# Loading the first key and query stacks from SyncE, the first scores in the other buffer, an early Exp, and another order of work on TensorE in the latent attention

### Which function is being tuned?

```python
x = x + xattn(layernorm(x), ctx)        # x: 2 x 256 x 256, ctx: 2 x 4096 x 256
x = x + latent_attn(layernorm(x))       # low-rank q and kv, rotary part, causal mask, 16 heads
x = x + experts(layernorm(x))           # softmax router, one of 8 experts of 256 -> 1024 -> 256
# xattn: softmax(q k^T / 4) v per head, k = ctx Wk^T + bk, v = ctx Wv^T + bv, then Wo
```

### Which lines change?

SyncE's queue takes over the store of the query parts and the loads of the first stacks (groups 0 and 1 of the keys, 0 to 2 of the queries), each placed behind the store of a set chunk; GpSimd issues none of them any more. The first unit's scores go to score_b instead of score_a, so that all units have their buffers swapped, and they are issued before TensorE waits for the last values to be copied. A one-column Exp stands at ScalarE's start, behind the square root. In the latent attention, TensorE's round u had scores u+2, transposes u+1, values u; it now has scores u+2, transposes u, values u-1.

```diff
@@ scores' buffers
+        unit_banks = (score_b, score_a)
+        scores = [score[:, :, :].rearrange("p h n -> p (h n)") for score in unit_banks]
@@ gpsimd
-            eng.wait_ge(s_qs, 1)
-            for g in range(2):
-                for b in range(B):
...
-            eng.wait_ge(s_qst, 16 * 2 * B)
-            load_queries(eng, 0, s_q_first[0])
-            for q in range(QUARTERS):
-
-                for s in range(2):
-                    eng.wait_ge(s_ks[s], 2 * 16 * (HALF // (2 * QUARTERS)) * (q + 1))
-                load_keys(eng, 0, q, s_kq_first[0][q])
-                if q == 0:
-                    load_queries(eng, 1, s_q_first[1])
-
-            for q in range(QUARTERS):
-                load_keys(eng, 1, q, s_kq_first[1][q])
-            load_queries(eng, 2, s_q_first[2])
@@ sync
+            def store_queries():
+
+                sp.wait_ge(s_qs, 1)
...
+            def first_queries(i):
+
+                sp.wait_ge(s_qst, 16 * 2 * B)
+                load_queries(sp, i, s_q[i])
+
+            def first_keys(i, q):
+
+                for s in range(2):
+                    sp.wait_ge(s_ks[s], 2 * 16 * (HALF // (2 * QUARTERS)) * (q + 1))
+                load_keys(sp, i, q, s_kq[i][q])
+
             for n in range(NCHUNK):
                 if n + CTX_BUFS < NCHUNK:
...
+                if n == 1:
+                    first_keys(0, 0)
+                    store_queries()
+                if n in (2, 5, 14):
+                    first_queries((2, 5, 14).index(n))
+                if n in (4, 6, 8):
+                    first_keys(0, n // 2 - 1)
+                if n in (9, 10, 12, 13):
+                    first_keys(1, (9, 10, 12, 13).index(n))
@@ scalar
+            act.wait_ge(s_sd, 1)
+            act.activation(warm[:, 0:1], sd[:, 0, 1:2], ACT.Exp)
@@ tensor, end of the head
             pe.wait_ge(s_kf, NCHUNK * KT)
+            unit_scores(0, 0)
+
             pe.wait_ge(s_vr, NCHUNK)
-            for u in range(2):
-                unit_scores(0, u)
+            unit_scores(0, 1)
@@ tensor, latent attention
             unit_scores(0)
             unit_scores(1)
-            unit_transposes(0)
             for u in range(NU):
                 if u + 2 < NU:
                     unit_scores(u + 2)
-                if u + 1 < NU:
-                    unit_transposes(u + 1)
+                unit_transposes(u)
                 if u >= 2 and u % 2 == 1:
                     spread_sums(u // 2 - 1)
-                unit_values(u)
+                if u >= 1:
+                    unit_values(u - 1)
                 if u == NU - 2:
 
                     project_rows(0)
+            unit_values(NU - 1)
             spread_sums(NU // 2 - 1)
```

More of the change, by code:

```diff
@@ L125, in cross_attention @@
         recip = sb("recip", [P, 2, HG])
+        warm = sb("warm", [P, 1])
         o = xn[:].rearrange("p a c -> p (a c)").rearrange("p (q g j d) -> p q g j d", q=2, g=NG, j=HG)
@@ L139, in cross_attention @@
         q_banks = [score_b[:, 2 * k:2 * k + 2, :].rearrange("p a n -> p (a n)") for k in range(KT)]
-        scores = [score_a[:, :, :].rearrange("p h n -> p (h n)"), score_b[:, :, :].rearrange("p h n -> p (h n)")]
+        unit_banks = (score_b, score_a)
+        scores = [score[:, :, :].rearrange("p h n -> p (h n)") for score in unit_banks]
         s_x = sem("x_in")
@@ L167, in cross_attention @@
         s_kq = [[sem(f"key_stack_in_{i}_{q}") for q in range(QUARTERS)] for i in range(2)]
-        s_kq_first = [[sem(f"first_key_stack_in_{i}_{q}") for q in range(QUARTERS)] for i in range(2)]
         s_q = [sem(f"query_stack_in_{i}") for i in range(QBUFS)]
-        s_q_first = [sem(f"first_query_stack_in_{i}") for i in range(QBUFS)]
         s_sc = sem("scores_ready")
@@ L310, in _ @@
             load_ctx(2)
+            def store_queries():
+                sp.wait_ge(s_qs, 1)
+                for g in range(2):
+                    for b in range(B):
+                        i = b * GROUPS + g * KT
+                        dst = q_parts[i:i + KT, :, :, :]
+                        sp.dma_start(dst.rearrange("k (a d) j n -> (d j) (k a) n", d=D),
+                                     q3[g * R:(g + 1) * R, :, :, b * NQ:(b + 1) * NQ].rearrange("p k a n -> p (k a) n")).then_inc(s_qst, 16)
+            def first_queries(i):
[5 more added lines that the diff above has]
+                load_keys(sp, i, q, s_kq[i][q])
             for n in range(NCHUNK):
@@ L555, in max_job @@
                 if m % GJOBS == 0:
-                    pe.wait_ge(s_q_first[i] if i < QBUFS else s_q[i % QBUFS], 16 * QUERY_LOADS * max(1, i // QBUFS))
+                    pe.wait_ge(s_q[i % QBUFS], 16 * QUERY_LOADS * (i // QBUFS + 1))
                 if m % (GJOBS // QUARTERS) == 0:
                     q = m % GJOBS // (GJOBS // QUARTERS)
-                    pe.wait_ge(s_kq_first[i][q] if i < 2 else s_kq[i % 2][q], 16 * KEY_LOADS * max(1, i // 2))
+                    pe.wait_ge(s_kq[i % 2][q], 16 * KEY_LOADS * (i // 2 + 1))
                 wait_past(pe, s_jd, job_before(job))
@@ L656, in unit_scores @@
                 n = i * UNITS + u
-                score = (score_a, score_b)[u % 2]
+                score = unit_banks[u % 2]
                 if u == 0 and i > 0:
```

### What did one profiled run look like?

One profiled execution on the slowest core, in us unless ns is written; L12 is line 12 of the kernel. 1 busy time (PEld: TensorE's weight loads), 2 busy tenths in 40 slices (PEclk: granted clock), 3 DMA queues, 4 the chain that ended last, 5 costly groups with the idle time before them and its releaser, 6 DMA issues. The chain is left out here.

```text
span 734.3 us, 15749 instructions
## 1 busy us (share of the span) xinstructions
PE 657.0 (89%) x6372; PEld 408.0 (56%) x6372; DVE 475.6 (65%) x816; ACT 384.7 (52%) x540; POOL 75.7 (10%) x129
## 2 busy tenths in 40 slices
PE   6969996999999999999999999996989886299993
PEld 4644553454555555555555555444576555299992
DVE  4737995986999999999999997004533756110001
ACT  2332332347777776777767777980175651032320
POOL 2181191000000000000000000002410000200002
PEclk9988999898999999999999999997886998599997
DMA  6695698436334442334334400003950000664502
GB/s 219 160 260 127 187 231 239 115 87 158 81 73 77 96 92 56 87 88 97 75 69 89 85 4 2 2 2 90 350 174 2 1 1 1 207 239 150 185 22 72
DMA packets 55171, 79.86 MB, mean 109 GB/s; under 512 B 8440, under 2 KB 38648, under 8 KB 55096
## 3 DMA queue, kind: packets, MB, share of 16 engines
q1 hardware_dynamic: 50880, 70.04, 34.8%
q0 software_dynamic: 4224, 8.85, 5.2%
HBM read 61.57 MB, written 17.30 MB: 107 GB/s over the span
## 5 line engine op out<-in xcount | busy, mean ns | idle before, releaser
L435 DVE TENSOR_REDUCE wq<-bank 128x1 f32<-128x512 f32 x464 | 289.6, 683 | 22.1 <-PE bank L564 21.4
L389 ACT ACTIVATE probs<-score_a 128x1024 f32<-128x1024 f32 x128 | 131.1, 1025 | 74.6 <-PE score_a L668 74.3
L676 PE MATMUL bank<-probs,values 128*17 128x256 f32 x2048 | 136.6, 384 | 0.0
L389 ACT ACTIVATE probs<-score_b 128x1024 f32<-128x1024 f32 x128 | 130.3, 1018 | 1.1 <-PE score_b L668 1.1
L564 PE MATMUL bank<-kst,qst 64*128 64x512 bf16 x336 | 98.8, 390 | 8.5 <-DMA kst<-k_parts 6.5
L676 PEld LDWEIGHTS bank<-probs,values 128*17 128x17 f32 x2048 | 47.7, 97 | 53.9 <-issue 28.1
L668 PE MATMUL score_b<-qst,kst 64*128 64x256 bf16 (+1 forms) x768 | 74.7, 271 | 0.5
L607 PE MATMUL bank<-probs,wk 128*128 128x512 f32 x128 | 65.6, 646 | 5.7 <-DMA bk<-in_L_xattn_bk 5.7
L668 PE MATMUL score_a<-qst,kst 34*128 34x256 bf16 (+1 forms) x768 | 60.8, 273 | 3.6 <-ACT probs L389 1.8
L618 PE MATMUL score_a<-wv,probs 128*128 128x256 f32 x256 | 61.6, 387 | 0.0
L1460 ACT ACTIVATE hT<-h_bank,b 128x128 f32<-128x128 f32 x88 | 23.9, 383 | 70.7 <-PE h_bank L1520 70.7
(11 more groups left out here) (199 smaller groups left out, 753.7 us busy)
## 6 DMA issues: line engine op xcount, KB each, us to landing
w<-in_L_ffn_W SPq DMA_DIRECT2D x19, 1024.0 KB, 6.4
k_parts<-parts SPq DMA_DIRECT2D x32, 384.0 KB, 4.8
kst<-k_parts SPq DMA_DIRECT2D x48, 192.0 KB, 3.3
probs<-in_ctx SPq DMA_DIRECT2D x16, 512.0 KB, 5.1
kst<-k_parts SPq DMA_DIRECT2D x48, 128.0 KB, 3.7
kst<-k_parts POOLq DMA_DIRECT2D x16, 192.0 KB, 6.0
kst<-k_parts SPq DMA_DIRECT2D x48, 64.0 KB, 3.5
kst<-k_parts POOLq DMA_DIRECT2D x16, 128.0 KB, 7.1
```

Of the source, the lines that this page charges most:

```text
L389: act.activation(probs[r][:].rearrange("p h n -> p (h n)"), scores[u % 2], ACT.Exp).then_inc(s_ex, 1)
L435: v.reduce_max(maxes[:, k, c:c + 1], job_bank(job), AXX).then_inc(s_jd, 1)
L676: mm = pe.matmul(acc[32 * j:32 * j + D + 1, :], values[:, i // GROUPS * UNITS + u, i % GROUPS * HG + j, :], probs[u % len(probs)][:, j, :] ...
```

### How fast was the old version?

| What | Before |
|---|---|
| median of three runs | 728.73 us |
| profiled execution, its own time | 735.99 us |
| its span | 734.3 us |
| TensorE busy | 657.0 us (89%) |
| VectorE busy | 475.6 us (65%) |
| ScalarE busy | 384.7 us (52%) |
| mean granted TensorE clock | 0.936 |

### Faster or slower?

The kernel now needs 3.3% less time.

| | Before | After |
|---|---|---|
| median of five runs | 730.77 us (726.24 to 735.28) | 707.53 us (700.83 to 710.19) |
| ratio | | 0.9666, 95% interval 0.9617 to 0.9715 |
| profiled execution, its span | 734.3 us | 699.0 us |
| mean granted clock in it | 0.936 | 0.97 |

The kernel is 3.3% faster. The two profiled executions differ by 35.3 us and not by 23.2 as the medians do, because the one after is the fastest of its five, and the one before (735.99 us) is above all five of its own. So the stages are compared first as the traces have them, and the part of the clock is taken out further down. A stage ends where its first or last instruction of a named kind starts.

A forecast was written before the change was run, and what follows sets the result against it. TensorE was taken to set the pace of the whole kernel. Chunk 11, chunk 5, the body's start and the latent attention summed to 8 + 2 + 2.5 + 6 = 18.5 us, so 710 us from 728.7, range 702 to 719.

The forecast's parts named there:

- Chunk 11: In the head: ScalarE's 8.1 us wait for a part store goes once the loads are spread over the chunks; 8 us won.
- Chunk 5: In the head: TensorE's 6.5 us wait for the first stacks shrinks only in part; 2 us won.
- The delay of chunk 3's store: In the head: the store of chunk 3 queues behind SyncE's 18 loads in a row, at about 0.5 us each.
- The body's start: Exp table load of 1.28 us leaves the path and first scores skip waiting for the values' copy; 2.5 us together.
- The body kept its pace: In the body: TensorE is 98.8% busy, so swapped buffers change nothing there.
- The latent attention: TensorE's own work, 5.3 us a pair, becomes the bound instead of 6.53; 6 of 9.6 us counted over eight pairs.
- The way to a slower kernel: In the head: SyncE's longer queue delays 11 chunks by 2 to 3 us each, about 735 us; slower given 0.03.

### Why was the prediction right, and where its terms were off?

I predicted 710 us, in a range of 702 to 719, and measured were 707.53 us. The two main causes are those it named, but both were sized too small. TensorE's new order in the latent attention cuts a pair of units from 6.53 to 5.35 us and the whole stage by 13 us; with this order alone the kernel took 721.75 us against 732.57 before. Placing the first loads in the head one group a chunk, with the first key quarter in front, removed two stalls and shortened the head by 12 to 14 us in the traces; with the loads moved to SyncE alone the kernel took 723.98 us against the same 732.57, and with the same order and chunks on GpSimd's queue 720.53 against 731.23.

That the time came out within 2.5 us is in part luck. I counted 18.5 us won. The same terms come to 26.4 us in the traces, as two were too small by 12 us together and two effects took back 4. But the medians differ by 23.2 only, and the 728.7 us that I started from lay 2 below the median of five; both brought the time back towards the forecast.

- **Chunk 11: 8 us expected, 7.8 measured.** I took as gone a wait of ScalarE for a part store, put down to the burst of 42 loads on GpSimd's queue. The step from store to store went from 18.1 to 10.35 us. In two more traces with the old loads the step was 17.2 and 16.4, so 6 to 8 us is the fair size. The reason was the burst and not the queue. With the loads left on GpSimd and only the second stack's spread, SyncE's part stores in that stretch landed in 5.5 us where they had taken 11.9, and the step was 10.5 us. With the loads on SyncE in a burst the kernel took 732.02 us, as much as before the change (731.23 beside it). The Trainium skill says, on the page "DMA: Bandwidth & Descriptors" under "Issuing engines are not separate DMA queues", that transfers started by different engines share the same 16 DMA engines and interleave there. By that rule a burst on one engine's queue can slow the other's transfers, and the traces agree with their 11.9 and 5.5 us.
- **Chunk 5: 2 us expected, 7 measured.** This was the step that failed in the head. TensorE's wait for the first stacks was 6.5 us. I thought that SyncE would issue 18 loads in a row behind the query parts' store, so that the stacks would come hardly earlier. In fact six of them, the key quarter, go ahead of that store, and only the 12 query loads stand behind it. The first max job started at 48.25 us and not at 54.76, and chunk 5's store went out 6.95 us earlier. What I had missed is the order: the key quarter was loaded last on GpSimd and now goes first, while the query parts are still being split. With that order on GpSimd's queue the wait fell from 6.5 to 2.9 us and chunk 5's store went out at 63.64, 3.2 us earlier than before; on SyncE the wait was 0.33 and the store went out at 59.93. So the queue has a share too: the 16 KB query loads landed in 1.7 us from SyncE and in 3.4 from GpSimd. How large the share is stays open, as in that trace the input also arrived 2.9 us later. The delay of chunk 3's store that I had feared is there (47.50 where it was 41.70), but TensorE was busy 11.75 of 12 us from 48 to 60 us.
- **Given back: not expected.** The loads now come just in time, and TensorE waits twice for a key quarter, 3.7 us together. The two stalls were worth 7.0 and 7.8 us, 14.7 together, and chunk 11's store goes out 11.8 us earlier (118.89 against 130.70); the two steps between part stores that hold these waits grew by 1.1 and 2.1 us (from 9.7 to 10.7 and from 8.5 to 10.6).
- **The body's start: 2.5 us expected, 1.5 measured.** The Exp's table load was to leave the path, and the first scores were no longer to wait for the copy of the values. The gap from the last copy of values to the first Exp went from 3.16 to 1.62 us. The table load of 1.28 us left the path; the earlier scores gave 0.26, as the first Exp then waits 0.60 us for VectorE's last split of keys. The page "ScalarE: Activation LUTs" of the Trainium skill puts a switch of tables, under "What ACT_TABLE_LOAD costs", at 1.28 us for the load and 1.38 for a drain. The trace agrees with the first and shows nothing of the second on this path: the first Exp followed the load at once, 165.30 to 166.60. The body kept its pace, as expected: 324.2 us with this part alone, 325.0 before.
- **The latent attention: 6 us expected, 13 measured.** The mechanism was the one I gave (the scores stood behind transposes and values although their buffer was free, and VectorE's wait for them fell from 1.85 to 0.55 us), and the bound was, too: 5.35 us a pair against the 5.3 of TensorE's work. TensorE's transposes had waited for ScalarE, with the next scores behind them, and TensorE was busy 5.4 us of a pair's 6.53. In the new order it waits for no other engine and is busy 10.0 of 10 us. The term that was mis-sized is the cut from the 9.6 us worked out to 6, for which I gave no reason: 9.4 us came, the end of the stage gained 2.4 us besides, and the first pairs the rest.
- **The way to a slower kernel**, SyncE's longer queue holding back context loads and stores, is real, but not at this spacing. It came about only when 42 loads stood in a row in that queue, where no context load or part store was issued for 23 us, ScalarE waited 10.4 us for a store, and the kernel took 732.02 us.

By the traces the head and the order give 25 to 27 us, and the timed ratio gives 24.4 us (20.8 to 28.0). The 35.3 us between the two profiles hold some 8 us besides. I put them down to the granted clock: 3 us are the dip described below, 3.4 lie in the stretch ahead of the units (mean clock 0.87 before, 0.93 after) and 2.1 in the body (0.99 and 1.00). Only the dip's price is measured by itself.

What stays open: the three changes at the body's start were measured together and not one by one. The loads moved to SyncE alone won 11.8 to 13.7 us in the trace's head, but only 4.6 to 10.5 in the timed runs. There is a profile of one of those runs only, so I can't say where the slower ones lose it.

### What carries over to other kernels?

When loads for a later stage run beside a stage that lives on its own loads and stores, give each group a place in that stage, at least one step ahead of its use (here one step left waits of 3.7 us), and load first what is ready first. The queue that issues them mattered less here than the spacing: a burst cost about 5 us on GpSimd's queue and 7 to 8 on SyncE's, while spread loads in the right order gave most of the gain on either. In a loop over units with two buffers, look at what stands in TensorE's order ahead of the next scores. If it waits there for another engine, let the work that ends a unit run one unit later, so that the scores, which the other engines need, don't stand behind that wait.

### What did the runs show beside it?

- **The spread between runs goes with the granted clock.** The kernel before took 727.03 us at a mean clock of 0.950 and 737.65 at 0.937. That is as much as a single part of the change is worth. Whether the clock or something that moves it comes first isn't shown.
- **A dip at the start of the latent units comes and goes.** In the kernel before the clock was 0.61 from 543 to 553 us, with TensorE busy 8.7 of 10 us, and 0.53 in the ten microseconds below, near the lower of its two levels (1.2 and 2.4 GHz), with TensorE busy throughout. From 524 to 543 us it had been 1.00, with TensorE busy 17.9 of 19 us. Just ahead of the fall TensorE stood idle for 1.3 us (to 543.25), but the kernel after has as short a gap there and stays at 1.00. In three kernels with the old order and a long dip (0.51 for ten microseconds, then 0.63 or 0.64) this stage took 64.3 us, in two with a short one (0.83, then 1.00) 61.4; with the new order it took 51.4 with a dip and 48.4 without. So the dip costs 3 us in either order. No run here shows what sets it off.

```profile
553.00:563.00 10.00, 10.00 (x69) 6.66 (x68) 2.58 (x5) 4.11 (x10) 0.00 (x0) 0.53 0.00 0
```

- **A stall in the head costs more than its length.** In the kernel before TensorE stood still for 5.3 us in chunk 11, and in the stretch after it (126 to 136 us) the clock was 0.69; four key matmuls that took 1.88 us elsewhere took 3.66 there (the rows below). In the kernel after the whole stretch from 48 to 150 us has a mean clock of 1.00, where it was 0.92.

```profile
110.16 1.88 PE L607 MATMUL bank<-probs,wk 128*128 128x512 f32 x4
...
128.81 3.66 PE L607 MATMUL bank<-probs,wk 128*128 128x512 f32 x4
```
